# First attention's scores as 64-row tiles into two banks, keys unpadded, one bank for both attentions' transposed probabilities

**Profile.** How to read it: one execution, slowest core, us unless ns; L and a number is a source line. 1 busy time by engine, 2 the same in 40 slices (tenths; PEclk the granted TensorE clock), 3 DMA queues, 4 the chain that set the end, 5 groups by cost and what they waited for, 6 DMA issues and landing times.

```text
span 392.3 us, 6779 instructions
## 1 busy us (share of the span) xinstructions
PE 358.5 (91%) x2229; PEld 265.8 (68%) x2244; DVE 217.2 (55%) x576; ACT 191.5 (49%) x689; POOL 98.2 (25%) x131
## 2 busy tenths in 40 slices
PE   2799999999999789899999999899898998999996
PEld 1356866566878567578878778677574767676774
DVE  3822234625163967768658758676658674335333
ACT  1212123254644538586486396485546575625331
POOL 8100200012120313615343334245231332300000
PEclk9999999999999999999999999999999999999999
DMA  5982670410032000100001001000000000000000
GB/s 141 311 278 83 186 216 1 149 48 0 2 122 94 4 23 0 26 1 17 10 0 27 0 2 24 3 3 23 0 3 0 2 1 2 0 3 11 18 0 28
DMA packets 24007, 18.22 MB, mean 46 GB/s; under 512 B 3237, under 2 KB 20517, under 8 KB 23845
## 3 DMA queue, kind: packets, MB, share of 16 engines
q1 hardware_dynamic: 23540, 17.71, 15.0%
q10 hardware_dynamic: 432, 0.08, 0.1%
HBM read 17.25 MB, written 0.52 MB: 45 GB/s over the span
## 4 chain that ended last, share of the span: by engine, by line
PE 74%; DVE 12%; issue 6%; ACT 6%; DMA 1%; POOL 0%; ACTq 0%; DVEq 0%
PE bank L653 7%; PE bank L520 6%; PE bank L504 6%; PE bank L590 6%; PE bank L641 6%; PE bank L424 6%; PE bank L442 5%; PE bank L530 5%; PE bank L601 5%; PE bank L554 4%; PE bank L454 4%; PE bank L428 4%; PE bank L545 3%; PE bank L507 3%; ACT prob L795 2%
## 5 line engine op out<-in xcount | busy, mean ns | idle before, releaser
L984 DVE TENSOR_REDUCE negmax<-bank 128x4 f32<-128x512 f32 x64 | 44.1, 689 | 47.2 <-PE bank L590 26.4
L795 ACT ACTIVATE prob<-bank,negmax 128x128 f32<-128x128 f32 x128 | 45.2, 368 | 29.0 <-DVE negmax L984 29.0
L366 POOL TENSOR_TENSOR prob<-prob,rinv 128x512 f32<-128x512 f32 x32 | 33.3, 1040 | 103.8 <-DVE rinv L990 103.7
L804 ACT ACTIVATE probT<-bank 128x512 f32<-128x512 f32 x64 | 38.1, 597 | 14.0 <-PE bank L530 13.8
L601 PEld LDWEIGHTS bank<-probT,v 128*128 128x128 f32 x256 | 32.1, 191 | 8.8 <-issue 8.0
L520 PE MATMUL bank<-k,q 128*128 128x256 f32 x128 | 33.6, 385 | 2.6 <-ACT prob L795 2.6
L590 PE MATMUL bank<-ew,qk 128*128 128x512 f32 x64 | 32.7, 592 | 3.2 <-DVE ew L1158 1.7
L601 PE MATMUL bank<-probT,v 128*128 128x128 f32 x256 | 34.5, 280 | 0.0
L1059 DVE SCALAR_TENSOR_TENSOR sT<-bank,wtok,sT 128x128 f32<-128x128 f32 x64 | 18.0, 344 | 28.9 <-PE bank L653 28.9
L653 PEld LDWEIGHTS bank<-hid_all,xTw 128*128 128x128 f32 x256 | 30.5, 192 | 4.5 <-issue 4.3
L920 DVE TENSOR_SCALAR hid_all<-bank 128x512 f32<-128x512 f32 x20 | 13.8, 691 | 34.0 <-PE bank L424 17.6
(11 more groups left out here) (147 smaller groups left out, 670.0 us busy)
## 6 DMA issues: line engine op xcount, KB each, us to landing
ew<-in_L_cond_expert_wi SPq DMA_DIRECT2D x8, 512.0 KB, 3.9
ew<-in_L_cond_expert_wo SPq DMA_DIRECT2D x8, 512.0 KB, 5.2
hid_all<-in_L_ffn_w SPq DMA_DIRECT2D x1, 1024.0 KB, 4.9
sw<-in_L_cond_share_wi SPq DMA_DIRECT2D x3, 256.0 KB, 4.7
sw<-in_L_cond_share_wo SPq DMA_DIRECT2D x3, 256.0 KB, 5.6
x_all<-in_x SPq DMA_DIRECT2D x2, 256.0 KB, 4.9
wq_s<-in_L_attn_Wq SPq DMA_DIRECT2D x1, 512.0 KB, 6.0
wk_s<-in_L_attn_Wk SPq DMA_DIRECT2D x1, 512.0 KB, 6.8
```

What stands on the lines that cost most here:

```text
L366: g.tensor_tensor(part, part, rinv[t][b % 2][:, heads].unsqueeze(2).broadcast_to([P, HG, P]), ALU.mult).then_inc(norm_done[t], 1)
L795: last = a_(prob[t][b % 2][:, head, :], b_score[t][:, h * P:(h + 1) * P], ACT.Exp, bias=negmax[t][b % 2][:, head:head + 1], accum_out=rows ...
L804: a_(probT[t][m % 2][:, :, :], b_probT[t][:, :], ACT.Copy).then_inc(pT_done[t], 1)
L984: v.tensor_reduce(negmax[t][b % 2][:, g * HG:(g + 1) * HG], b_score[t][:, :].rearrange("p (h k) -> p h k", h=HG), AX.X, ALU.max, negate=Tr ...
```

**Timings so far.**

| what | value |
|---|---|
| median of 3 runs | 392.09 us (391.93 to 394.85) |
| profiled execution, span | 392.3 us |
| TensorE matmuls busy | 358.5 us (91%) |
| TensorE weight loads busy | 265.8 us (68%) |
| VectorE busy | 217.2 us (55%) |
| ScalarE busy | 191.5 us (49%) |
| GpSimd busy | 98.2 us (25%) |
| TensorE's share of the chain that ended last | 74% |
| granted clock, each of the 40 slices | 9 or more tenths |

**Task.**

```python
# first attention: H, DH = 16, 64; x is [8, 128, 128]
q = (x @ Wq).reshape(b, s, H, DH)
k = (x @ Wk).reshape(b, s, H, DH)
v = (x @ Wv).reshape(b, s, H, DH)
scores = jnp.einsum('bqhd,bkhd->bhqk', q, k) * SCALE
attn = jax.nn.softmax(scores, axis=-1)
out = jnp.einsum('bhqk,bkhd->bqhd', attn, v).reshape(b, s, H * DH)
return out @ Wo + bo
...
# second attention: H = 16, hd = 8, causal
att = jnp.einsum("bhqd,bhkd->bhqk", q, k) / jnp.sqrt(jnp.asarray(hd, x.dtype))
att = jnp.where(causal, att, jnp.asarray(-jnp.inf, att.dtype))
att = jax.nn.softmax(att, axis=-1)
y = jnp.einsum("bhqk,bhkd->bhqd", att, v)
```

**Change tried.** The keys are copied to SBUF unpadded, by one copy of 128 rows instead of two of 64. Each 128x256 matmul of the first attention's scores becomes two matmuls over 64 rows with 128 columns, even heads into bank 2, odd heads into bank 3 (`pair`). The row maximum reads both banks in one instruction, the exponentials read either. The second attention's scores move to bank 4, and bank 5 takes the transposed probabilities of both attentions, so each group of transposes also waits for the last copy of the other attention. Experts' work moves to earlier slots, since it uses banks 4 and 5.

```diff
-        bank = [ctx.enter_context(nc.psum_tensor(f"bank{i}", [P, 512], F32)) for i in range(8)]
+        low = [ctx.enter_context(nc.psum_tensor(f"bank{i}", [P, 512], F32)) for i in range(2)]
+        pair = ctx.enter_context(nc.psum_tensor("pair", [P, 2, 512], F32))
+        high = [ctx.enter_context(nc.psum_tensor(f"bank{i}", [P, 512], F32)) for i in range(4, 8)]
+        bank = [low[0], low[1], pair[:, 0, :], pair[:, 1, :], *high]
...
-        k1 = [sb(f"k1_{i}", [P, NCH, 2, P]) for i in range(2)]
+        k1 = [sb(f"k1_{i}", [P, NCH, P]) for i in range(2)]
...
-        b_proj, b_adapt, b_score, b_probT, b_out1, b_out2 = bank[0], bank[1], bank[2:4], bank[4:6], bank[6], bank[7]
+        b_proj, b_adapt, b_score2, b_probT, b_out1, b_out2 = bank[0], bank[1], bank[4], bank[5], bank[6], bank[7]
+        half_score = pair[:, :, 0:256]
...
+        lag = 3
...
-        up_in_slot = {1: 11, 3: 12, 5: 13}
-        down_in_slot = {0: 10, 2: 11, 4: 12, 6: 13}
+        up_in_slot = {1: 11, 2: 12, 3: 13}
+        down_in_slot = {0: 10, 2: 11, 3: 12, 4: 13}
...
                 for c in range(2):
                     ch = 2 * g + c
-                    last = mm(b_score[0][:, c * 256:(c + 1) * 256], q1[b % 2][:, ch, :],
-                              k1[b % 2][:, ch, :, :], start=True, stop=True)
+                    for odd in range(2):
+                        rows = slice(odd * DH1, (odd + 1) * DH1)
+                        last = mm(pair[:, odd, c * P:(c + 1) * P], q1[b % 2][rows, ch, :],
+                                  k1[b % 2][rows, ch, :], start=True, stop=True)
                 last.then_inc(scores[0], 1)
 
             def transpose_probs(t, b, g):
                 m = b * NG + g
                 pe.wait_ge(norm_done[t], m + 1)
-                if m:
-                    pe.wait_ge(pT_done[t], m)
+                if t == 0 and m == 0:
+                    pe.wait_ge(relu_sem(n_uses - 1), n_uses // 2)
+                fills = (m, m - lag * NG) if t == 0 else (min(m + lag * NG + 1, B * NG), m)
+                for att in range(2):
+                    if fills[att] > 0:
+                        pe.wait_ge(pT_done[att], fills[att])
                 for h in range(HG):
-                    last = nc.tensor.transpose(b_probT[t][:, h * P:(h + 1) * P],
+                    last = nc.tensor.transpose(b_probT[:, h * P:(h + 1) * P],
                                                prob[t][b % 2][:, g * HG + h, :], ident[:, :])
                 last.then_inc(pT_psum[t], 1)
...
+                part = negmax[t][b % 2][:, g * HG:(g + 1) * HG]
+                if t == 0:
+                    v.tensor_reduce(part.rearrange("p (c o) -> p o c", o=2),
+                                    half_score.rearrange("p o (c k) -> p o c k", c=2), AX.X, ALU.max,
+                                    negate=True).then_inc(negmax_done[t], 1)
...
             def evac_k(b, half):
-                dve.wait_ge(pad_done, 4)
                 dve.wait_ge(proj_done, 6 * b + 3 + half)
                 if b >= 2:
                     dve.wait_ge(scores[0], NG * (b - 1))
-                for odd in range(2):
-                    rows = slice(odd * DH1, (odd + 1) * DH1)
-                    last = v.tensor_copy(k1[b % 2][rows, 4 * half:4 * half + 4, odd, :],
-                                         b_proj[rows, :].rearrange("p (c k) -> p c k", c=4))
-                last.then_inc(k_evac, 1)
+                v.tensor_copy(k1[b % 2][:, 4 * half:4 * half + 4, :],
+                              b_proj[:, :].rearrange("p (c k) -> p c k", c=4)).then_inc(k_evac, 1)
```

More of the change, by code:

```diff
@@ L227, in hidden_bank @@
         def hidden_bank(n):
-            return bank[n % 4] if n < group_uses else (b_score[1], b_probT[1])[n % 2]
+            return bank[n % 4] if n < group_uses else (b_score2, b_probT)[n % 2]
         def shared_bank(si):
@@ L234, in picked_bank @@
             return bank[6] if b < GB else b_adapt
-        gate_bank = (b_score[0], b_out2)
+        gate_bank = (bank[2], b_out2)
         up_in_projection = {0: 9, 2: 10}
         down_in_projection = {1: 8, 3: 9}
-        up_in_slot = {1: 11, 3: 12, 5: 13}
-        down_in_slot = {0: 10, 2: 11, 4: 12, 6: 13}
+        up_in_slot = {1: 11, 2: 12, 3: 13}
+        down_in_slot = {0: 10, 2: 11, 3: 12, 4: 13}
         combine_in_slot = {2 * NG: 4, 2 * NG + 1: 5, 3 * NG: 6, 4 * NG: 7}
@@ L249, in hidden_moe @@
         def hidden_moe(n):
-            return (b_score[0], b_probT[0], b_score[1], b_probT[1])[n % (2 if n < NE * MC else 4)]
+            return (bank[2], bank[3], b_score2, b_probT)[n % (2 if n < NE * MC else 4)]
         def relu_sem(n):
@@ L352, in _ @@
             for s in range(2):
-                g.memset(k1[s][:, :, :, :], 0.0).then_inc(pad_done, 1)
                 g.memset(v2[s][:, :], 0.0).then_inc(pad_done, 1)
@@ L416, in up @@
                     n = first_use[k] + j
[L417 to L420, removed]
+                    if n in (group_uses, group_uses + 1):
+                        pe.wait_ge(shared_out, NS)
                     elif n >= 4:
@@ L588, in score2 @@
                 pe.wait_ge(k2_done, b + 1)
-                mm(b_score[1][:, :], ident_bf[:, :], causal[:, :, :], start=True, stop=False)
-                mm(b_score[1][:, :], qk2[b % 2][:, 0, :], k2[b % 2][:, g * HG:(g + 1) * HG, :],
+                mm(b_score2[:, :], ident_bf[:, :], causal[:, :, :], start=True, stop=False)
+                mm(b_score2[:, :], qk2[b % 2][:, 0, :], k2[b % 2][:, g * HG:(g + 1) * HG, :],
                    start=False, stop=True).then_inc(scores[1], 1)
@@ L632, in moe_in @@
                     pe.wait_ge(exp_done[0], B * NG)
-                    pe.wait_ge(pT_done[0], B * NG)
                 if n == NE * MC:
@@ L794, in exponentials @@
                     head = g * HG + h
-                    last = a_(prob[t][b % 2][:, head, :], b_score[t][:, h * P:(h + 1) * P], ACT.Exp,
+                    src = pair[:, h % 2, (h // 2) * P:(h // 2 + 1) * P] if t == 0 else b_score2[:, h * P:(h + 1) * P]
+                    last = a_(prob[t][b % 2][:, head, :], src, ACT.Exp,
                               bias=negmax[t][b % 2][:, head:head + 1], accum_out=rowsum[t][b % 2][:, head:head + 1])
@@ L803, in evac_probs @@
                     act.wait_ge(pv_done[t], m - 1)
-                a_(probT[t][m % 2][:, :, :], b_probT[t][:, :], ACT.Copy).then_inc(pT_done[t], 1)
+                a_(probT[t][m % 2][:, :, :], b_probT[:, :], ACT.Copy).then_inc(pT_done[t], 1)
             def evac_q(b, half):
@@ L983, in rowmax @@
                 dve.wait_ge(scores[t], NG * b + g + 1)
-                v.tensor_reduce(negmax[t][b % 2][:, g * HG:(g + 1) * HG],
-                                b_score[t][:, :].rearrange("p (h k) -> p h k", h=HG), AX.X, ALU.max,
-                                negate=True).then_inc(negmax_done[t], 1)
+                part = negmax[t][b % 2][:, g * HG:(g + 1) * HG]
[3 more added lines that the diff above has]
+                                    negate=True).then_inc(negmax_done[t], 1)
+                else:
+                    v.tensor_reduce(part, b_score2[:, :].rearrange("p (h k) -> p h k", h=HG), AX.X, ALU.max,
+                                    negate=True).then_inc(negmax_done[t], 1)
             def inverse(t, b, g):
@@ L1150, in _ @@
                         dve.wait_ge(pv_done[1], NG * (a - 1))
+                    dve.wait_ge(pad_done, 2)
                     v.tensor_copy(v2[a % 2][:, :].rearrange("p (h w) -> p h w", h=H)[:, :, 0:DH2],
```

**Outcome.** Slower: a run takes 1.4% more time than it did.

The changed kernel took 398.61 us (median of 4 runs, 397.1 to 401.54) beside 393.47 us of the kernel before: a ratio of 1.0142, 95% interval 1.009 to 1.0194. It is slower by 1.4%. The profiled execution has a span of 395.4 us and is timed at 397.11 us, at the lower end of its runs.

The account below looks back on a forecast made before the run. TensorE was taken to set the pace while both attentions run; 392 - 5 (tiles) - 1 (key copy) + 3 (shared bank) gave 389 to 390 us, forecast as 391 us, no change within 1%, range 384 to 402 us.

Parts of the forecast that it names:

- the loss in one PSUM bank for two attentions: Transposes wait for ScalarE's copy of the other attention, in some 20 slots with both attentions: estimated cost 3 us.
- the gain of the 64-row tiles: First attention's scores on TensorE: a group costs about 0.72 us instead of 0.87, saving 5 us over 32 groups.
- the shorter key copy: The shorter copy of keys was to help by a microsecond at most, since only TensorE time and new waits count.
- strongest way to the other side: Tiles' weight loads not side by side: group 1.15 us, 9 us more, near 402 us; a little less likely than overlap.

**Why the prediction was wrong.**

The sum came to 389 to 390 us, with the loss in one PSUM bank for two attentions taken at 3 us, the gain of the 64-row tiles at 5 us, and that of the shorter key copy at a microsecond at most. It was moved up to 391 us, no change, for the chance that the tiles' weight loads would not overlap. The measured kernel was 1.4% slower. The step that failed is the cost of the shared bank: 3 us in the sum, over 10 us measured. Two gains had the wrong size as well, and a third had no term.

Steps are told here as in the description of the pipeline, each from the first transpose of its adapter to that of the next; from step 4 on both attentions use the shared bank.

**The main cause: both attentions share one bank for transposed probabilities, and TensorE waits for ScalarE's late copies out of it.** With nothing but that shared bank put into the kernel before, the time rose from 394.14 to 405.15 us, a ratio of 1.0261 (1.02 to 1.0321). In its trace the steps before the bank is shared keep their length, and steps 4 to 8, those with both attentions, grow by 10.26 us, with waits before transposes that sum to 10.0 us. TensorE's whole idle time in these steps grew by 9.1 us, from 5.0 to 14.0, and of the 10.26 us some 1.55 are a lower clock in step 6. In the changed kernel the same five steps grew by 10.75 us.

**Why 3 us was wrong.** The prediction judged the wait from one place, where transposes had begun 0.15 us before the copy of the other attention ended, and added a little for the first slot. It did not follow the order of ScalarE's program in that slot: the copy stands behind four exponentials, which wait for a row maximum, which stands behind a 2.28 us instruction of VectorE. In step 6 of the changed kernel the second attention's transposed probabilities lay ready at 219.42 us while ScalarE stood idle until 220.09 us for that row maximum; then it took 1.9 us for the exponentials and the queries before the copy, and TensorE stood still for 1.89 us. When that one copy was moved ahead of the exponentials in the first slot of each step, the changed kernel fell from 398.61 to 391.2 us. So it is the place of the copy in the order, not the bank as such, that costs most of the loss. With that move 3.5 us remain in steps 7 and 8, where most waits come in later slots; in one of step 8, of 1.56 us, the copy stood behind exponentials too, those of the second attention.

**A second price of the same waits: the clock.** In the changed kernel steps 5 and 6 have the same wait (1.88 and 1.89 us) and took the same time in the kernel before (27.64 and 27.63 us), but step 6 took 30.55 us and step 5 28.99. Busy times by stretch of the changed kernel (columns: stretch, its length, PE, PEld, DVE, ACT and POOL busy, granted clock, DMA share, GB/s):

```profile
220.00:222.00 2.00, 0.83 (x4) 0.14 (x2) 0.95 (x3) 1.91 (x10) 0.93 (x3) 1.00 0.00 0
222.00:224.00 2.00, 1.28 (x12) 1.14 (x12) 0.00 (x0) 2.00 (x11) 0.00 (x0) 0.86 0.00 0
224.00:226.00 2.00, 2.00 (x12) 1.78 (x10) 0.78 (x2) 1.47 (x7) 0.72 (x1) 0.50 0.00 0
226.00:228.00 2.00, 2.00 (x16) 1.57 (x16) 0.00 (x0) 1.30 (x6) 0.32 (x1) 0.79 0.00 0
```

In the first two stretches, which hold the wait, TensorE was busy for 2.11 us; in the third the granted clock is 0.50, that is 1.2 GHz instead of 2.4, and eight projection matmuls take 2.07 us instead of 1.06 to 1.16. That is the 1.56 us by which step 6 exceeds step 5. In step 7 a stretch at 0.54 and one at 0.61 follow the 1.45 us wait, and the step took 26.29 us against 24.96 with the shared bank alone, whose clock stayed full there: 1.33 us. Together the clock took about 2.9 of the 10.75 us, an estimate from these differences. With the copy moved forward, the waits of steps 5 and 6 shrank to 0.2 us and the traced clock stayed full in both. The Trainium skill, page "TensorE: Matmul & The Clock Gate", section "What's actually happening", says that the clock is granted by how busy TensorE has recently been. The falls behind waits agree with it; but in step 5 TensorE was busy for 2.12 of the four microseconds around its wait, 191 to 195 us, and kept its clock at 1.00. The prediction had no term for this.

**The 64-row tiles: the overlap was right, its price too low.** The prediction took a group from 0.87 us to 0.72. Measured, the tiles hold TensorE for 0.65 us, but the group ahead of them lost 0.09 us and the one behind 0.11 us, so that a slot took 2.27 us instead of 2.29. So the gain of 5 us was not there. That is one slot of step 4, but whole steps say the same: with the copy moved forward, steps 5 and 6 took 27.61 us each, tiles, single key copy and waits of 0.2 us included, beside 27.64 and 27.63 before. The prediction's strongest way to the other side, 402 us by weight loads that do not overlap, did not happen either: the eight loads (L526) take 0.52 us, where eight of full height, those of the projections (L508), take 0.97. Timeline of the changed kernel, weight loads in step 4:

```profile
166.05 0.97 PEld L508 LDWEIGHTS bank<-cT,wq_s 128*128 128x128 f32 x8
...
171.32 0.52 PEld L526 LDWEIGHTS pair<-k,q 64*128 64x128 f32 x8 [0.17 <-issue]
```

So it is luck that the range, whose upper end stood for those loads, holds the measured time. The Trainium skill, page "TensorEngine Tiling (Array Packing)", section "Key Properties", says that tiles can load weights and multiply in parallel and that a change of tiling mode drains TensorE. The loads agree with the first; the 0.09 and 0.11 us fit the second, but no run shows that a drain is their cause.

**The single copy of the keys: the right kind, nearly four times too small.** VectorE copies a half of the keys in 0.69 us instead of 1.39. With two copies put back into the kernel whose ScalarE copy had been moved forward, all else the same, it took 395.19 instead of 391.64 us: 3.55 us for a term of one at most. The copy matters before the second attention joins, where TensorE waits for VectorE: with two copies, the values' matmuls of step 3 stood 0.70 us for a copy that ran late behind those of the keys. The prediction looked at later steps, where TensorE is busy throughout, and took them for all of them.

**The start: a gain with no term at all.** The unpadded keys need no zeros, so GpSimd has two memsets of about 1.8 us fewer at the start. In the kernel before, two tiny VectorE instructions (8 and 12 elements a partition) took 5.19 and 5.11 us and ended with the last memset; behind them stood the copy for which TensorE's first expert matmul waited. With the padding written later and nothing else changed, the kernel before fell from 394.14 to 390.49 us, a ratio of 0.9913 (0.9889 to 0.9938). The prediction's stretch of trace began far behind this.

**The sum as it should have been.** By the traces: start -3.5, the rest of the way to step 3 -4.1, steps 4 to 8 +10.75 (waits, and about 2.9 of it clock), in all +3.1 us, as the spans 392.3 and 395.4 say. Of the 4.1 us, 3.2 are the copy of the keys by the pair of kernels that differ in it alone; the rest is not pinned down, and no run moved the experts' work by itself. The timed medians differ by 5.1 us, about 2 more than the two spans. Most of this, 1.5 us, is that two of the changed kernel's four runs were at a mean clock of 0.98 rather than 0.99 and took 400.1 and 401.5 us, so that the median lies above the traced 397.11. The rest is that the trace of the kernel before is not at its median either: in other runs a span of 392.3 us goes with a time of 394.14, beside a median of 393.47. What stays open is why the clock falls after some of these waits and not after others of nearly the same length: step 5 kept it.

**What to carry to other kernels.**

Before two streams are put on one buffer, follow the freeing instruction (here the copy out of the bank) back through the program order of its engine: what stands ahead of it, and what that waits for. If one late producer stands there, every user of the buffer now waits for it, and moving the freeing instruction forward may give back most of the loss. Read the start and the less loaded steps as well as the busy ones: an instruction that is free in one stage sets the pace in another, and initialisation on an otherwise idle engine can stop a neighbour.

**What the runs showed of the hardware.**

- A VectorE cast of 8 elements and a reduction of 12 took over 5 us and ended together with GpSimd's memsets: at 11.4 us where there were four of them, at 7.9 us where there were two. The Trainium skill, page "GPSIMD Engine Reference", section "Specifications", says that the two engines share SBUF interfaces and contend when VectorE runs in a two-port mode or has two SBUF inputs. The common ends at two different times, and the 3.65 us that moving two memsets gave, show that the memsets hold VectorE up; 5.19 us is long for an instruction of eight elements. That it is this contention is not shown: no run tells in which mode the cast ran, nor which of the two instructions was the one held.
- In 64-row tiles eight records of 128 columns follow each other so that all take 0.71 us, where full-height records of 128 columns take 1.05; in the slot compared, the groups before and behind the tiles took 0.09 and 0.11 us longer.
- The granted clock fell to 0.50 after a standstill of 1.89 us, and that cost nearly as much again (1.56 us). After one of 1.88 us with the same work around it, it stayed at 1.00.
